# A four-layer block: centred weights before layer norms, a residual read straight from PSUM, and maxima over partitions by TensorE

### What is the reference?

```python
def _layernorm(x, axis=-1, eps=1e-05):
    m = jnp.mean(x, axis=axis, keepdims=True)
    v = jnp.var(x, axis=axis, keepdims=True)
    return (x - m) / jnp.sqrt(v + eps)

# x: (4, 1024, 256) float32
def _L0_attn_ref(x, A_log, WB, bB, WC, bC, Wd, bd, Wo, bo):
    A = -jax.nn.softplus(A_log)
    B_t = jnp.einsum('bld,nd->bln', x, WB) + bB
    Delta = jax.nn.softplus(jnp.einsum('bld,nd->bln', x, Wd) + bd)
    dA = jnp.exp(A * Delta)
    dB = (dA - 1.0) / (A + EPS) * B_t
    conv = jnp.cumprod(dA, axis=1)
    Ct = jnp.concatenate([ones, conv[:, :-1, :]], axis=1)
    s = jnp.cumsum(dB / (Ct + EPS), axis=1)
    X_state = Ct * s
    return jnp.einsum('bln,dn->bld', Ct * X_state, Wo) + bo

def _L0_ffn_ref(x, W, b, V_r, C):
    return jnp.einsum('bsd,od->bso', x, W) + b + jnp.einsum('bsr,or->bso', jnp.einsum('bsd,dr->bsr', x, V_r), C)

def _L1_attn_ref(q, wq, wk, wv, wo):
    Q, K, V = (jnp.einsum('bsd,ed->bse', q, w) for w in (wq, wk, wv))
    attn = jax.nn.softmax(jnp.einsum('bqe,bke->bqk', Q, K) / SCALE, axis=-1)
    out = jnp.einsum('bqk,bke->bqe', attn, V)
    out = jnp.transpose(out, (0, 2, 1)).reshape(B, S, D)
    return jnp.einsum('bsd,ed->bse', out, wo)

def _L1_ffn_ref(x, fast_b, w_fc, w_proj, u, v, gate):
    h = _bitlinear(x, w_fc) + gate * (x @ v.T @ fast_b.T @ u.T)   # weights rounded to -1, 0, 1 times a scale per row
    r = jnp.maximum(h, 0.0)
    return _bitlinear(r * r, w_proj)

x = x + _layernorm(_L0_attn_ref(_layernorm(x), ...))
x = x + _layernorm(_L0_ffn_ref(_layernorm(x), ...))
x = x + _layernorm(_L1_attn_ref(_layernorm(x), ...))
x = x + _layernorm(_L1_ffn_ref(_layernorm(x), ...))
```

### What was edited?

The weights that produce the outputs of l0, f0 and a are centred once, in the preparation, so that those outputs have mean zero over the 256 columns: `wo_center`, `lin_center`, `b_center` and `o_center`. Their layer norms then need the mean square alone: ScalarE takes it straight from PSUM (Square with a sum), GpSimd adds epsilon and takes the power -0.5, and VectorE computes `bank * rs + x` in one pass over the PSUM bank, which it frees. The stream is centred once per pair at the start of a batch (`l0_center`), its mean is kept (`keep`) and added back in the last layer norm (f1y). The norms of f0, a and f1 therefore use a mean square too, by VectorE. The two maxima over partitions move from GpSimd to a transpose, a VectorE maximum and a product with ones. All orders are new, and the last batch has orders of its own (`..._LAST`). Of the order lists one is shown.

```diff
 PE_STEPS = steps("""
-    scores.0 scores.1 l0_xT.0 scores.2 l0_xT.1 l0_xT.2 l0_proj.0 pv.0 l0_xT.3 l0_proj.1 scores.3 pv.1 scores.4
-    scores.5 wo.0 pv.2 pv.3 scores.6 scores.7 pv.4 wo.1 l0_out.0 l0_out.1 pv.5 l0_out.2 wo.2 pv.6 f1_xT.0 pv.7
-    f1_xT.1 wo.3 low.0 f1_xT.2 l0_out.3 fc.0 fc.1 f0_xT.0 f1_xT.3 fc.2 low.1 fc.3 f0_xT.1 f0_out.0 fc.4 f0_out.1
-    fc.5 fc.6 f0_xT.2 f0_xT.3 fc.7 f0_out.2 f0_out.3 a_xT.0 proj.0 a_xT.1 proj.1 proj.2 a_xT.2 a_xT.3 proj.3 G.0
+    scores.0 scores.1 scores.2 l0_xT.0 l0_xT.1 scores.3 pv.0 l0_xT.2 l0_proj.0 l0_xT.3 scores.4 l0_proj.1 pv.1
+    scores.5 wo.0 scores.6 pv.2 scores.7 pv.3 pv.4 wo.1 pv.5 l0_out.0 l0_out.1 wo.2 pv.6 l0_out.2 f1_xT.0 pv.7
+    f1_xT.1 wo.3 low.0 f1_xT.2 l0_out.3 f0_xT.0 fc.0 fc.1 fc.2 f1_xT.3 f0_xT.1 fc.3 low.1 f0_out.0 f0_out.1 fc.4
+    fc.5 f0_xT.2 fc.6 fc.7 f0_xT.3 proj.0 f0_out.2 proj.1 f0_out.3 proj.2 a_xT.0 a_xT.1 proj.3 a_xT.2 a_xT.3 G.0
     G.1 V.0 V.1
 """)
+PE_LAST = steps("""
+    scores.0 scores.1 scores.2 scores.3 pv.0 pv.1 scores.4 scores.5 wo.0 scores.6 pv.2 pv.3 scores.7 pv.4 wo.1
+    pv.5 wo.2 pv.6 f1_xT.0 pv.7 f1_xT.1 wo.3 low.0 fc.0 f1_xT.2 fc.1 f1_xT.3 fc.2 low.1 fc.3 fc.4 fc.5 fc.6 fc.7
+    proj.0 proj.1 proj.2 proj.3
+""")
...
+PREC = ([(n, ("a_res", 2 * (j % 2) + i), ("f0_res", j)) for n in ("DVE_STEPS",) for j in range(4) for i in range(2)]
+        + [("POOL_STEPS", ("keep", 0), ("l0_stat", 0))])
...
-def run_batches(engine, B, first, order, prepare, run):
+def run_batches(engine, B, first, order, last, prepare, run):
     for s in first:
         if in_front(s):
     with engine.Fori(0, B - 1) as b:
         for s in order:
             run(b + 1 if in_front(s) else b, s)
-    for s in order:
-        if not in_front(s):
-            run(B - 1, s)
+    for s in last:
+        run(B - 1, s)
...
+        def wait_residual(engine, b, kind, j):
+            if kind == "a":
+                wait_read(engine, b, T_free, NT, T_USE[("wo", j)])
+            else:
+                wait_read(engine, b, F_free, NF, F_USE[(kind + "_out", j)])
...
+                if step == "big_T":
+                    pe.wait_ge(big_ready, 4)
+                    pe.transpose(ps_T[0:4, 0, 0:P], big[:, 0, :], ident[:, :]).then_inc(big_T, 1)
+                    return
+                if step == "big_B":
+                    pe.wait_ge(big_max, 2)
+                    pe.matmul(ps_T[:, 1, 0:4], ones_b[0:4, :], m_diag[:, 0:4], start=True, stop=True) \
+                      .then_inc(all_big, 1)
+                    return
+                if step == "h_T":
+                    pe.wait_ge(h_ready, 1)
+                    pe.transpose(ps_T[0:1, 0, 0:P], hb[:, 3, 0:1], ident[:, :]).then_inc(h_T, 1)
+                    return
+                if step == "h_B":
+                    pe.wait_ge(h_max, 1)
+                    pe.matmul(ps_T[:, 1, 0:1], ones_b[0:1, :], m_diag[0:1, 5:6], start=True, stop=True) \
+                      .then_inc(all_h, 1)
+                    return
...
-                        pe.wait_ge(prep_ev, PREP.index(("wo_T", 0)) + 1)
+                        pe.wait_ge(wo_centered, 3)
...
-            def F_copy(b, s, o, i):
-                act.wait_ge(F_full, b * NF + F_USE[s] + 1)
-                act.activation(o, i, ACT.Copy).then_inc(F_free[F_USE[s] % 2], 1)
+            def powers(kind, bank, junk, j):
+                for h, t in enumerate(pair_tiles(kind, j)):
+                    last = act.activation(junk[:, t, :], bank[:, h * D:(h + 1) * D], ACT.Square, scale=1.0 / 16,
+                                          accum_out=power[kind][:, t:t + 1])
+                last.then_inc(power_ready[kind], 1)
...
-            def norm_y(b, kind, y, j):
-                act.wait_ge(nb_ready[kind], b * 4 + j + 1)
-                for t in pair_tiles(kind, j):
-                    last = act.activation(y[:, t, :], y[:, t, :], ACT.Identity, bias=nb[kind][:, t:t + 1],
-                                          scale=rs[kind][:, t:t + 1])
-                last.then_inc(normed[kind], 1)
...
+                if step == "l0_center":
+                    act.wait_ge(normed["l0"], b * 4 + j + 1)
+                    for t in pair_tiles("l0", j):
+                        last = act.activation(xin[:, t, :], xin[:, t, :], ACT.Identity, bias=nm["l0"][:, t:t + 1])
+                    last.then_inc(l0_centered, 1)
                 if step in ("l0_out", "f0_out"):
-                    if step == "f0_out":
-                        act.wait_ge(added["l0"], b * 4 + 4)
-                    F_copy(b, s, y_f[:, 2 * j:2 * j + 2, :], kd(F_bank(s)))
-                if step in ("l0_norm_y", "f0_norm_y"):
-                    norm_y(b, step[:2] + "y", y_f, j)
+                    act.wait_ge(F_full, b * NF + F_USE[s] + 1)
+                    powers(step[:2] + "y", F_bank(s), xn_f, j)
                 if step == "f1_xT":
                     act.wait_ge(T_full, b * NT + T_USE[s] + 1)
...
-                if step in ("a_norm_y", "f1_norm_y"):
-                    norm_y(b, step[:-7] + "y", y_b, j)
+                        act.wait_ge(added_f1, b * 4 + 1)
+                    powers("ay", T_bank(s), xn_b, j)
+                if step == "f1_norm_y":
+                    act.wait_ge(nb_ready, b * 4 + j + 1)
+                    for t in pair_tiles("f1y", j):
+                        last = act.activation(y_b[:, t, :], y_b[:, t, :], ACT.Identity, bias=nb["f1y"][:, t:t + 1],
+                                              scale=rs["f1y"][:, t:t + 1])
+                    last.then_inc(normed["f1y"], 1)
                 if step == "low":
                     act.wait_ge(T_full, b * NT + T_USE[s] + 1)
...
+                if step == "wo_center":
+                    dve.wait_ge(prep_ev, PREP.index(("wo_T", 0)) + 1)
+                    dve.tensor_reduce(cm[0:N + 1, 0:1], wo_ssm[:, :], AX_X, ALU.add).then_inc(wo_centered, 1)
+                    dve.wait_ge(wo_centered, 1)
+                    dve.tensor_scalar(cm[0:N + 1, 1:2], cm[0:N + 1, 0:1], -1.0 / D, None, ALU.mult) \
+                       .then_inc(wo_centered, 1)
+                    dve.wait_ge(wo_centered, 2)
+                    dve.tensor_scalar(wo_ssm[:, :], wo_ssm[:, :], cm[0:N + 1, 1:2], None, ALU.add) \
+                       .then_inc(wo_centered, 1)
+                if step == "b_center":
+                    dve.wait_ge(w_loaded["lin"], 64)
+                    dve.tensor_reduce(cm[0:1, 2:3], n_b[:, 0, :], AX_X, ALU.add).then_inc(b_centered, 1)
+                    dve.wait_ge(b_centered, 1)
+                    dve.tensor_scalar(cm[0:1, 3:4], cm[0:1, 2:3], -1.0 / D, None, ALU.mult).then_inc(b_centered, 1)
+                    dve.wait_ge(b_centered, 2)
+                    dve.tensor_scalar(n_b[:, 0, :], n_b[:, 0, :], cm[0:1, 3:4], None, ALU.add) \
+                       .then_inc(b_centered, 1)
+                if step in ("lin_center", "o_center"):
+                    f, s, c, w = ((f_lin, lin_centered, 4, "lin") if step == "lin_center" else
+                                  (f_o, o_centered, 8, "o_T"))
+                    dve.wait_ge(prep_ev, PREP.index((w, 0)) + 1)
+                    dve.tensor_reduce(cm[:, c:c + 2], f, AX_X, ALU.add).then_inc(s, 1)
+                    dve.wait_ge(s, 1)
+                    dve.tensor_scalar(cm[:, c + 2:c + 4], cm[:, c:c + 2], -1.0 / D, None, ALU.mult).then_inc(s, 1)
+                    dve.wait_ge(s, 2)
+                    for k in range(KD):
+                        last = dve.tensor_scalar(f[:, k, :], f[:, k, :], cm[:, c + 2 + k:c + 3 + k], None, ALU.add)
+                    last.then_inc(s, 1)
+                if step == "big_diag":
+                    dve.wait_ge(big_T, 1)
+                    dve.tensor_reduce(m_diag[:, 4:5], ps_T[0:4, 0, 0:P], AX_X, ALU.max).then_inc(big_max, 1)
+                    dve.wait_ge(big_max, 1)
+                    dve.tensor_scalar(m_diag[:, 0:4], ident[0:4, 0:4], m_diag[:, 4:5], None, ALU.mult) \
+                       .then_inc(big_max, 1)
+                if step == "h_one":
+                    dve.wait_ge(h_T, 1)
+                    dve.tensor_reduce(m_diag[0:1, 5:6], ps_T[0:1, 0, 0:P], AX_X, ALU.max).then_inc(h_max, 1)
...
             def norm(b, kind, o, i, j):
                 dve.wait_ge(rstd_ready[kind], b * 4 + j + 1)
                 for t in pair_tiles(kind, j):
-                    last = dve.tensor_scalar(o[:, t, :], i[:, t, :], mv[kind][:, t, 0:1], rs[kind][:, t:t + 1],
-                                             ALU.subtract, ALU.mult)
+                    if kind == "l0":
+                        last = dve.tensor_scalar(o[:, t, :], i[:, t, :], mv[kind][:, t, 0:1], rs[kind][:, t:t + 1],
+                                                 ALU.subtract, ALU.mult)
+                    else:
+                        last = dve.tensor_scalar(o[:, t, :], i[:, t, :], rs[kind][:, t:t + 1], None, ALU.mult)
                 last.then_inc(normed[kind], 1)
+            def powers(kind, x, junk, j):
```

(158 more changed lines are left out.)

89 lines of the change are left out of this document (46 added, 43 removed).

### What does the profiler show before the change?

The page is one execution under the profiler, slowest core; times in us unless marked ns, Lnnn a source line. Parts: engine busy times, 40 slices in busy tenths (PEclk is TensorE's granted clock), DMA queues, the critical chain, the costliest instruction groups (busy, mean ns, idle before and its releaser), DMA issues.

```text
span 638.4 us, 9869 instructions
## 1 busy us (share of the span) xinstructions
PE 502.8 (79%) x3216; PEld 337.3 (53%) x3216; DVE 467.9 (73%) x1222; ACT 378.8 (59%) x611; POOL 297.4 (47%) x490
## 2 busy tenths in 40 slices
PE   4916352878988889879978889789979799997894
PEld 2616231544775466446754476356844565675353
DVE  5749646386988987658978795759889786657563
ACT  3756424258667883458567755376678746464772
POOL 2531718020357896211386885203478981015336
PEclk9967585799999999989999999999999999999898
DMA  7200001015440002136410011244400002643001
GB/s 229 74 1 0 1 2 66 0 34 67 84 82 2 2 2 99 38 66 84 83 34 0 1 64 52 55 61 88 83 2 1 1 13 68 107 85 60 2 1 66
DMA packets 76314, 29.63 MB, mean 46 GB/s; under 512 B 70482, under 2 KB 72932, under 8 KB 76260
## 3 DMA queue, kind: packets, MB, share of 16 engines
q1 hardware_dynamic: 76260, 28.93, 20.9%
HBM read 7.95 MB, written 4.19 MB: 19 GB/s over the span
## 4 chain that ended last, share of the span: by engine, by line
PE 31%; DVE 24%; ACT 16%; POOL 14%; issue 12%; SPq 1%; DMA 1%; POOLq 0%; ACTq 0%; DVEq 0%
PE ps_S L601 14%; PE ps_T L601 5%; DVE nmax L1276 3%; PE ps_F L601 3%; DVE xn_f L1179 2%; ACT pr L949 2%; ACT xn_f L848 2%; PE ps_T L707 2%; PE ps_F L609 2%; DVE st_f L1167 2%; DVE r L1301 2%; POOL xf L1375 1%; DVE st_ay L1167 1%; DVE xT_f L1193 1%; POOL ve_f L1361 1%
## 5 line engine op out<-in xcount | busy, mean ns | idle before, releaser
L601 PE MATMUL ps_S<-xT_a,gT 128*128 128x512 f16 x384 | 86.7, 379 | 7.6 <-ACT pr L913 4.0
L601 PE MATMUL ps_S<-xT_b,t_fc 128*128 128x512 f16 x256 | 68.8, 392 | 11.1 <-DVE tT L1272 11.0
L609 PE MATMUL ps_F<-ident,xn_f 128*128 128x128 f32 x192 | 34.3, 307 | 53.3 <-DVE xn_f L1179 44.1
L707 PE MATMUL ps_T<-vv,pT 128*128 128x256 f16 x512 | 62.3, 276 | 4.3 <-DVE on L1287 2.6
L601 PEld LDWEIGHTS ps_S<-xT_a,gT 128*128 128x128 f16 x384 | 36.6, 98 | 52.1 <-ACT pr L913 6.8
L913 ACT ACTIVATE pr<-ps_S,nmax,c_qk 128x1024 f32<-128x1024 f32 x32 | 38.4, 1200 | 34.5 <-DVE nmax L1279 34.5
L601 PE MATMUL ps_T<-t_pr,r 128*128 128x256 f16 x512 | 57.9, 273 | 1.1 <-DVE r L1301 1.1
L609 PEld LDWEIGHTS ps_F<-ident,xn_f 128*128 128x128 f32 x192 | 24.4, 156 | 64.8 <-issue 43.4
L707 PEld LDWEIGHTS ps_T<-vv,pT 128*128 128x128 f16 x512 | 50.0, 99 | 15.3 <-DVE on L1287 4.1
L601 PEld LDWEIGHTS ps_T<-t_pr,r 128*128 128x128 f16 x512 | 49.8, 98 | 7.7 <-issue 1.3
L601 PEld LDWEIGHTS ps_S<-xT_b,t_fc 128*128 128x128 f16 x256 | 24.9, 100 | 41.9 <-DVE tT L1272 9.8
(11 more groups left out here) (265 smaller groups left out, 1307.3 us busy)
## 6 DMA issues: line engine op xcount, KB each, us to landing
xin<-in_L_attn_x SPq DMA_DIRECT2D x8, 512.0 KB, 3.7
out<-xb SPq DMA_DIRECT2D x16, 256.0 KB, 2.3
r<-in_L_ffn_w_fc SPq DMA_DIRECT2D x1, 1024.0 KB, 7.1
r<-in_L_ffn_w_proj SPq DMA_DIRECT2D x1, 1024.0 KB, 5.8
pT<-p_part SPq DMA_TRANSPOSE x64, 3.1
p_part<-in_L_ffn_W SPq DMA_DIRECT2D x1, 256.0 KB
xb<-in_L_attn_wq SPq DMA_DIRECT2D x1, 256.0 KB, 2.9
xb<-in_L_attn_wk SPq DMA_DIRECT2D x1, 256.0 KB, 3.3
```

Of the source, the lines that this page charges most:

```text
L601: last = pe.matmul(dst, lhsT, rhs, start=(n == 0), stop=(n == len(terms) - 1))
L609: last = pe.transpose(bank[:, k * D + t * P:k * D + (t + 1) * P], xn[:, tile, k * P:(k + 1) * P], ident[:, :])
L707: pe.matmul(out, pT[:, j % 2, HI, q, :], vv[:, r, q, :], start=(q == 0 and r == HI), stop=False)
```

### What were the times without the change?

| | us |
|---|---|
| median of 3 runs | 639.77 (636.83 to 641.31) |
| profiled execution: time | 640.18 |
| profiled execution: span | 638.4 |
| TensorE matmul busy | 502.8 (79%) |
| VectorE busy | 467.9 (73%) |
| ScalarE busy | 378.8 (59%) |
| GpSimd busy | 297.4 (47%) |

### What did the forecast say?

TensorE was taken to bound the kernel after the first batch is in, an engine-to-engine chain before that and at the end; fill 14, loop 15 and tail 3 us sum to 32 us, so 640 becomes 608 us, range 588 to 630.

### Did it help?

The edit saved 8.8% of the run time.

The kernel after takes 583.2 us (median of 4 runs, 582.3 to 585.86), the kernel before on the same chip 640.48 us (636.83 to 641.31): a ratio of 0.912, 95% interval 0.907 to 0.917. That is 57 us less, where 32 us were forecast and 588 us was the lower end of the range.

What follows compares the result with a forecast made beforehand.

Steps and rivals of the forecast that it cites:

- the path of a pair of tiles: Layer output in PSUM to end of addition, 12 pairs a batch: 6.3 us becomes an estimated 3.4 us.
- The fill: Before the first G product at 115.26 us: shorter links, less GpSimd queueing and a removed gap, less centring, save 14 us.
- the 3 us allowed for the centring of weights: Preparation, on the path before the first batch: centring the weights adds about 3 us, subtracted from the saving there.
- 17 us in the sum: Before the first G product, without the centring cost: three links 9 us, GpSimd queueing 2 us, a gap 6.02 us.
- The gap of 6.02 us behind GpSimd's maximum over partitions: At 89.09 us, before the first G product: the chain waits behind that maximum; all 6.02 us go.
- shorter links: Before the first G product: three pair paths from PSUM to the end of the addition, shortened, save 9 us.
- less queueing on GpSimd: Before the first G product: no more queueing between additions and reciprocal roots on GpSimd, saving 2 us.
- The end: Last batch: one shorter pair path and an order of its own save 3 us.
- The loop: Three periods between batches: 5 us saved in each, 15 us in all, from TensorE's idle time.
- a quarter of TensorE's idle time: Per period of 138.1 us, about 22 us idle: a quarter comes back, 5 us, as VectorE loses about 7 us.
- The rival: Two-bank rings: half of 48 fused passes delay TensorE 1.5 us, costing 36 us, kernel 659 us; slower by over 1%: 0.06.

### Why was the prediction wrong in size?

**The main cause of the measured 57 us is that cheaper layer-norm steps and orders made for them act together in the loop.** The period of a batch in the loop fell from 136.0 to 123.7 us, and neither half of the change gave that by itself. Means of three periods, in us, from kernels with steps and orders exchanged:

| | old loop orders | new loop orders |
|---|---|---|
| old steps | 136.0 | 144.9 |
| new steps | 142.5 (the best of three placements) | 123.7 |

Each half alone made the kernel slower as it was tried: the new steps in the old orders took 646.1 us at best, the old steps in the new orders 675.9 us, against 638 to 640 us before and 583.2 us with both. The old steps were placed in the new orders in one way only, and no new orders were made for the old steps, so what orders alone could give them is not shown. The three periods account for 36.8 of the 54.4 us by which the span shrank.

- **That the path of a pair of tiles, from a layer's output in PSUM to the stream, would shorten from 6.3 to about 3.4 us: right as a sum of durations, not as the time that passes.** The forecast added up the instructions of a pair. In the kernel after, a pair of f0 in the fill goes from the squares to the end of the residual in 3.2 us, from 91.69 to 94.88 us:

```profile
91.69 0.85 ACT xn_f L898 x4
...
92.61 0.28 POOL ve_f0y L1489
...
92.95 1.02 POOL rs_f0y L1491
94.00 0.88 DVE xf L1304 x2
94.88 0.60 DVE xT_a L1319
```

In the loop of the kernel before, waits stood between the instructions of a pair: from the start of the copy out of PSUM to the end of the addition, the pairs of l0 and f0 took 8.3 to 23.6 us, 14.6 us in the mean (one of l0 from 178.09 to 201.67 us). In the kernel after they take 3.2 to 5.8 us, 4.3 us in the mean. That alone is not the gain: with the new steps in the old orders they took as little, 2.8 to 5.4 us, and the period was 142.5 us.

- **The fill, 14 us forecast: right in sum.** The first G product came at 100.67 instead of 115.26 us, 14.6 us earlier. The layer outputs of l0 start 3.1 us later (63.09 instead of 59.98 us), near the 3 us allowed for the centring of weights, though the trace does not say that centring is the reason; from there on 37.6 us remain of 55.3 us, 17.7 us less, against 17 us in the sum. The gap of 6.02 us behind GpSimd's maximum over partitions is gone from the chain; how the other 11.7 us divide between shorter links and less queueing on GpSimd is not shown.
- **The end, 3 us forecast from one shorter link and an order of its own: right,** 3.1 us; the two were not told apart.
- **The loop, 5 us a period forecast: the term that was mis-sized.** It measured 12.3 us. I took a quarter of TensorE's idle time as recoverable because VectorE has less to do. VectorE lost 10.1 us of work in the middle period, not 7 us, and GpSimd 17.2 us, not 22 us; but VectorE's load was the wrong lever: 8.1 us a period of extra VectorE work in the kernel after cost 2.1 us. The length of the links (the paths of the pairs) is a stronger one, in the new orders: a GpSimd addition of 1.04 us in each of the 12 links of a batch cost 8.5 us a period, the same addition behind the link 2.7 us. At the 5.7 us between them, 12.5 us of added path cost 0.46 us per us; the change took 12 x 2.9 = 35 us of durations off the path, at that rate 16 us. The rate is an estimate and does not hold in the old orders: there, with the old steps, links that were shorter by about 1.5 us, with GpSimd relieved by 13 us, gave only 2.8 us a period. I had no term for the new orders.
- **TensorE's idle time came back by half, not by a quarter,** 19.6 to 9.8 us in the middle period, and its own work became 3.4 us shorter. Part of that is the clock: the same 776 to 778 matmuls were busy in a period for 115.10 us at a mean granted clock of 0.99 (the kernel after), 118.51 us at 0.98 (before), 122.39 us at 0.94 (new steps placed when ready in the old orders) and 125.83 us at 0.92 (old steps in the new orders). The forecast had no term for it.
- **The rival, that the PSUM rings of two banks would make TensorE wait because the residual holds a bank longer: small in the kernel after, large in other orders.** In the kernel after TensorE waits for residuals for 12.5 us in the whole run (5.0 + 4.4 + 1.8 + 1.3 us). With the new steps in the old orders and the residual two places later, the two largest waits of TensorE are for residuals, 22.3 and 19.8 us, and the kernel takes 679.9 us; in the best placement in the old orders these waits are 40 us in all. So the risk was real and the new orders are what takes it away. Which engine's order does most of it stays open, as the four were only exchanged together.

### What carries over to other kernels?

Where engines take hand-written orders, a change that moves when a result is ready or a buffer is free has to be judged with orders made for it: here the new steps cost 8 us in the old orders (646.1 us against 637.9 us for the kernel before on the same chip) and, with orders of their own, the kernel gained 57 us. Forecast the loop from what the busiest engine waits for in its own order, not from a fraction of another engine's busy time; and take the length of a path from the trace, from its first start to its last end, not from a sum of durations. To weigh a cost in a pipelined loop, put the same extra work once on the path and once beside it; the difference, 5.7 us a period here for 12.5 us, is what that much path is worth in those orders.

### What did the runs show of the hardware beyond that?

A GpSimd instruction of a few elements can take as long as a VectorE one that runs beside it. Two engines of the kernel before around 358 us, VectorE and then GpSimd (start us, us, engine, line, instruction):

```profile
358.48 1.22 DVE L1301 TENSOR_TENSOR r<-pr,r 128x1024 f16<-128x1024 f32 x1
```

```profile
358.25 1.50 POOL L1361 TENSOR_TENSOR ve_f<-mv_f,ln_eps 128x2 f32<-128x2 f32 x1
359.84 0.69 POOL L1364 TENSOR_TENSOR rs_f<-ve_f,half_neg 128x2 f32<-128x2 f32 x1
360.49 0.20 POOL L1359 TENSOR_TENSOR nm_f0y<-mv_f0y,neg_one 128x2 f32<-128x2 f32 x1
360.64 0.20 POOL L1361 TENSOR_TENSOR ve_f0y<-mv_f0y,eps_f0y 128x2 f32<-128x2 f32 x1
```

The addition of 128x2 at 358.25 us takes 1.50 us and ends with the VectorE subtraction of two SBUF tensors of 128x1024 beside it; the one at 360.64 us takes 0.20 us. In the other direction, 7 of the 24 such subtractions of the kernel before took 1.93 to 2.92 us and the others 1.19 to 1.23 us; all 7 began while a GpSimd addition of 128x512 or product of 128x1024 was under way. Where such a product began during the subtraction (4 times), the subtraction took 1.2 us and the product 2.4 to 2.8 us, instead of the 1.9 us of the one at 354.02 us. The mean of the 24 was 1525 ns, and 1256 ns in the kernel after. How busy GpSimd is does not decide it: with the old steps in the new orders GpSimd worked as long (72.5 us a period) and the mean was 1243 ns. By the Trainium skill, GPSIMD Engine Reference, section Specifications, GpSimd shares its SBUF interfaces with VectorE and contends with its instructions that have two SBUF inputs; the rows agree. A link through GpSimd can thus be longer than the 0.20 us of such an addition suggests.

GpSimd's maximum over partitions is short and has long gaps on both sides:

```profile
87.72 0.38 POOL L1340 PARTITION_ALL_REDUCE hb<-hb  x1 [5.94 <-issue]
95.11 0.19 POOL L1359 TENSOR_TENSOR nm_f0y<-mv_f0y,neg_one 128x2 f32<-128x2 f32 x1 [7.01 <-issue]
```

The instruction takes 0.38 us, but GpSimd does nothing for 5.94 us before it and 7.01 us behind it. The profile names no releaser for either gap. The trace has an instruction of GpSimd's sequencer, MODIFY_POOL_CONFIG, at the start of each, at 81.98 and at 88.05 us; that it is what fills them was not tried.

Waits of TensorE came with a lower clock. In the period of the old steps in the new orders from 256.54 to 405.32 us, with TensorE idle for 23.0 us, the granted clock fell six times from 1.00 (2.4 GHz) to 0.50 (1.2 GHz), each time just behind a stand of TensorE of 1.5 to 3.2 us; its mean was 0.92. In the period of the kernel after, with 9.8 us idle, it fell once, behind a stand of 1.3 us; its mean was 0.99. The same matmuls took 10.7 us longer in the first than in the second.
